# A graph layer in fp32 on eight cores: six of the eight loads of x and u wait for a chunk of the adjacency matrix

## The chip, the cores and the metric

The kernel runs on the 8 cores of one Trainium2 chip, every core with one eighth of the rows of the output. The time of a run is the device time of the slowest core, in microseconds (us). Three runs of the kernel before gave 123.72, 124.24 and 124.42 us, median 124.24 us. The profile and the trace are of one further execution, read on its slowest core, core 4, unless another is named.

## The reference, cut to what matters

```
keep   = (u >= 0.1)
x_drop = x * keep / 0.9
y      = x + adj @ x_drop        # adj: 8192 x 8192, x and u: 8192 x 64, all fp32
out    = (y - mean(y)) / sqrt(var(y) + 1e-5)     # over the 64 columns of each row
```

Nearly all of the data is adj: 268 MB, of which each core reads its own 1024 rows (33.6 MB) once. Each core also reads all of x and u (4.2 MB). A core writes 0.26 MB.

## The kernel before, in words

The 8192 columns of adj are cut into 64 tiles of 128, and the 1024 rows of a core into 8 blocks of 128. Host code lays the input out so that every transfer is one contiguous piece with 128 partitions.

**adj** comes in three groups (`GROUPS`, L34). Group 0 has four blocks and 16 chunks of 4 tiles (1024 KB each, 8 KB in each partition); group 1 has three blocks, 10 chunks of 6 tiles and one of 4 (1152 KB and 768 KB); group 2 has one block and 9 chunks of 12, 12, 11, 9, 7, 5, 4, 3 and 1 tiles. That makes 36 loads, and SyncE (SP in the profile) issues them in this order at L136. Group 0 and group 2 have room of their own. Group 1 is written over group 0's room, so ahead of each load of group 1 SP waits at L134 until enough chunks of group 0 are used: the semaphore `adj_used` has to stand at 2, 3, 4, 5, 6, 7, 8, 9, 11, 12 and 12 for the eleven loads. Each load has a semaphore of its own, `adj_loaded[group][chunk]`, which reaches 16 when it has landed. The loads are numbered 0 to 35 below, so that chunks 0 to 15 are group 0, load 16 is the first of group 1 and load 25 its last but one.

**x and u** come in 8 parts of 8 tiles (512 KB each, 4 KB in each partition: 8 tiles of x, then 8 tiles of u). ScalarE (ACT) issues all eight at L156, one behind the other, at the start of its program; each has a semaphore `xu_loaded[part]`. ACT's next work is the square root at L167 for the first group of rows.

**VectorE** (DVE) takes the parts in order (L219 to L229): it waits for the part, then two operations over 128x512 make `x_drop` in place of u (L223, L228), and `drop_ready` counts the finished parts. After the last part it turns to the end of each group: copy from PSUM (L234), the sum with x (L239), statistics (L246, L251), the reciprocal (L255) and the normalised rows (L260).

**TensorE** (PE) takes the chunks in order: it waits for the chunk (L197), in group 0 at each eighth tile also for the part of x and u (L201), and multiplies tile after tile with `x_drop` held as weights and up to 512 columns of adj moving (L174), two matmuls in the trace for each tile. Part p is first needed at tile 8p, which is the first tile of chunk 2p. After its last matmul on a chunk it raises `adj_used` (L209). The sum comes out transposed, and PE turns it back at L181; the last two chunks of group 2 are multiplied without that detour (L206).

**The end.** ACT stores the rows of groups 0 and 1 once the last chunk has landed (L162 to L164), SP the last block (L139), and SP waits for both (L141).

The order of the loads is thus set by two queues: SP's for adj and ACT's for x and u. The change touches `scalar_program` alone (L153 to L156). Its semaphores `adj_loaded[0][...]` are raised by the loads of L136.

Of the kernel before, what the change touches and what calls it, by code (L numbers as in the profile page):

```python
# [61 lines left out]
def build(nc, xu, adj, out):  # L62
# [4 lines left out]
    with ExitStack() as ctx:  # L67
# [6 lines left out]
        def sem(name):  # L74
            return ctx.enter_context(nc.semaphore(name))
# [19 lines left out]
        adj_loaded = [[sem(f"adj_loaded{g}_{i}") for i in range(len(counts))] for g, (_, counts) in enumerate(GROUPS)]  # L95
# [57 lines left out]
        def scalar_program(act):  # L153
            for part in range(PARTS):
                cols = slice(part * 2 * PART_TILES * D, (part + 1) * 2 * PART_TILES * D)
                act.dma_start(x_and_u[:, cols], xu[part]).then_inc(xu_loaded[part], 16)  # L156
            act.wait_ge(eps_ready, 1)
            for g, (blocks, _) in enumerate(GROUPS):
                if g == LAST:

                    act.wait_ge(normed_ready, LAST)
                    act.wait_ge(adj_loaded[LAST][-1], 16)  # L162
                    early = slice(0, FIRST_BLOCK[LAST] * D)
                    act.dma_start(out[:, early], normed[:, early]).then_inc(out_stored, 16)  # L164

                act.wait_ge(var_ready, g + 1)
                nc.scalar.activation(std[:, 0:blocks], mean_var[:, 0:blocks, 1], ACT.Sqrt,  # L167
                                     bias=eps[:]).then_inc(std_ready, 1)
# [97 lines left out]
        sync_program(nc.sync)  # L266
        gpsimd_program(nc.gpsimd)
        scalar_program(nc.scalar)
        tensor_program(nc.tensor)
        vector_program(nc.vector)  # L270
# [35 lines left out]
```

## Time and profile before

| | |
|---|---|
| median of 3 runs | 124.24 us (123.72 to 124.42) |
| the profiled execution's own time | 123.9 us |
| its span on core 4, the slowest | 122.6 us (120.8 to 122.6 over the cores) |
| busy: PE, DVE, ACT | 73.1, 16.1, 2.2 us |
| HBM read, written | 37.75 MB, 0.26 MB |
| mean rate over the span | 310 GB/s |

The span runs from the first to the last instruction of the program on a core; the profiled execution's own time is 1.3 us longer than it. Busy time is read by stage and not as a share of the whole: an engine with idle time in front of each piece of work is waiting, and the table of waits says for what. Two queues carry the loads: q1 is SP's, q10 is ACT's. The granted clock is 1.00 where TensorE runs at 2.4 GHz and 0.50 where it runs at 1.2 GHz; a stretch with a value in between had some of both.

### The profile page before, as it was taken

The page shows a single profiled execution, that of the slowest core. Times are in us where ns is not written, and L with a number is a line of the kernel's source. Part 1 is how long each engine was busy: PE and PEld are TensorE (multiplying, and loading weights), DVE is VectorE, ACT ScalarE, POOL GpSimd, SP SyncE. Part 2 cuts the span into 40 slices and gives each one's busy share as a digit, 9 for nine tenths or more (in the row PEclk, how much of TensorE's full clock was granted, in tenths as well). Part 3 has the DMA queues.
Part 4 walks back from the last instruction along what each step waited for, and adds up shares of the span by engine and source line. Part 5 has one row for each costly group of instructions (what it writes and reads, how often), then busy time and mean ns, then how long its engine had stood idle before and what let it go on. Part 6 is the DMA issues. An engine that isn't in the chain of part 4 may idle for free.

```text
span 122.6 us, 939 instructions; the slowest of 8 cores (120.8 to 122.6 us)
## 1 busy us (share of the span) xinstructions
PE 73.1 (60%) x402; PEld 27.4 (22%) x402; DVE 16.1 (13%) x48; ACT 2.2 (2%) x4; POOL 1.1 (1%) x8
## 2 busy tenths in 40 slices
PE   0004846496177556566666678829765466976890
PEld 0001101011012011111111125203222122274790
DVE  0003123023123020000000114300000000053003
ACT  0000000000000000000000001300000000000000
POOL 3000000000000000000000000000000000000000
PEclk9999998559955899999999999985999999999999
DMA  3999999999999999999999999999999999999611
GB/s 72 278 273 305 321 307 333 334 356 361 330 354 342 335 345 345 347 337 342 329 347 347 322 352 346 349 331 328 340 331 316 312 355 341 344 344 324 247 43 55
DMA packets 6627, 38.06 MB, mean 310 GB/s; under 512 B 864, under 2 KB 1248, under 8 KB 3296
## 3 DMA queue, kind: packets, MB, share of 16 engines
q1 hardware_dynamic: 5328, 33.59, 81.8%
q10 hardware_dynamic: 1296, 4.42, 11.0%
q8 instruction: 3, 0.05, 0.1%
HBM read 37.75 MB, written 0.26 MB: 310 GB/s over the span
## 4 chain that ended last, share of the span: by engine, by line
DMA 57%; SPq 34%; PE 5%; issue 1%; DVE 1%; ACT 0%
DMA adj_ring<-adj_chunks 57%; SPq L136 34%; PE acc L174 4%; PE back L206 1%; DVE normed L260 0%; ACT std L167 0%; DVE stats L246 0%; PE back L181 0%; DVE mean_var L251 0%; DVE rstd L255 0%
## 5 line engine op out<-in xcount | busy, mean ns | idle before, releaser
L174 PE MATMUL acc<-adj_ring,x_and_u 128*64 128x512 f32 (+2 forms) x376 | 69.8, 509 | 45.8 <-DMA adj_ring<-adj_chunks 34.9
L174 PEld LDWEIGHTS acc<-adj_ring,x_and_u 128*64 128x64 f32 x376 | 24.3, 145 | 89.9 <-DMA adj_ring<-adj_chunks 59.5
L223 DVE SCALAR_TENSOR_TENSOR x_and_u<-x_and_u 128x512 f32<-128x512 f32 x8 | 5.5, 693 | 34.6 <-DMA x_and_u<-xu 34.6
L234 DVE COPY acc_sb<-acc 128x512 f32<-128x512 f32 (+2 forms) x3 | 1.5, 514 | 61.8 <-PE acc L174 61.8
L228 DVE TENSOR_SCALAR x_and_u<-x_and_u 128x512 f32<-128x512 f32 x8 | 3.4, 427 | 0.3
L181 PE MATMUL back<-twofold,acc_sb 128*128 128x64 f32 x16 | 2.4, 281 | 0.7 <-DVE acc_sb L234 0.7
L167 ACT ACT_TABLE_LOAD x1 | 1.3, 1283 | 76.1 <-DVE mean_var L251 76.1
L181 PEld LDWEIGHTS back<-twofold,acc_sb 128*128 128x128 f32 x16 | 2.0, 191 | 2.0 <-DVE acc_sb L234 1.4
L260 DVE TENSOR_SCALAR normed<-summed,mean_var,rstd 128x64 f32<-128x64 f32 x7 | 1.7, 310 | 0.1
L167 ACT ACTIVATE std<-mean_var,eps 128x4 f32<-128x4 f32 (+2 forms) x3 | 0.9, 296 | 42.2 <-DVE mean_var L251 42.2
L239 DVE TENSOR_TENSOR summed<-back,x_and_u 128x256 f32<-128x256 f32 (+1 forms) x2 | 0.8, 392 | 4.7 <-PE back L181 4.7
L206 PE MATMUL back<-x_and_u,adj_ring 128*128 128x64 f32 x8 | 1.3, 281 | 0.0
L246 DVE BATCH_NORM_STATS2 stats<-summed 128x6 f32<-128x64 f32 x7 | 1.1, 215 | 0.1
L206 PEld LDWEIGHTS back<-x_and_u,adj_ring 128*128 128x128 f32 x8 | 1.0, 191 | 0.2 <-DMA adj_ring<-adj_chunks 0.2
L251 DVE BATCH_NORM_AGGREGATE mean_var<-stats 128x2 f32<-128x6 f32 x8 | 0.9, 161 | 0.1
L255 DVE RECIPROCAL rstd<-std 128x4 f32<-128x4 f32 (+2 forms) x3 | 0.5, 173 | 2.4 <-ACT std L167 2.4
L194 PE MATMUL back<-x_and_u,identity 128*128 128x64 f32 x2 | 0.4, 275 | 0.0
L246 DVE BATCH_NORM_STATS2 stats<-back 128x6 f32<-128x64 f32 x1 | 0.2, 233 | 0.9 <-PE back L206 0.9
L260 DVE TENSOR_SCALAR normed<-back,mean_var,rstd 128x64 f32<-128x64 f32 x1 | 0.3, 345 | 0.0
L151 POOL TENSOR_TENSOR twofold<-identity 128x64 f32<-128x64 f32 x1 | 0.3, 318 | 0.1
L194 PEld LDWEIGHTS back<-x_and_u,identity 128*128 128x128 f32 x2 | 0.3, 192 | 0.0
L147 POOL TENSOR_SCALAR_AFFINE_SELECT identity<-identity 128x128 f32<-128x128 f32 x1 | 0.3, 292 | 0.2 <-POOL identity L145 0.2
(6 smaller groups left out, 0.7 us busy)
## 6 DMA issues: line engine op xcount, KB each, us to landing
adj_ring<-adj_chunks SPq DMA_DIRECT2D x16, 1024.0 KB, 37.5
adj_ring<-adj_chunks SPq DMA_DIRECT2D x10, 1152.0 KB, 37.3
x_and_u<-xu ACTq DMA_DIRECT2D x8, 512.0 KB, 23.7
adj_ring<-adj_chunks SPq DMA_DIRECT2D x3, 768.0 KB, 35.3
adj_ring<-adj_chunks SPq DMA_DIRECT2D x1, 704.0 KB, 34.2
adj_ring<-adj_chunks SPq DMA_DIRECT2D x1, 576.0 KB, 32.4
adj_ring<-adj_chunks SPq DMA_DIRECT2D x1, 448.0 KB, 30.0
adj_ring<-adj_chunks SPq DMA_DIRECT2D x1, 320.0 KB, 28.4
```

The lines of the kernel that those rows point to most:

```text
L136: sp.dma_start(adj_ring[:, at:at + width], block).then_inc(adj_loaded[g][i], 16)
L167: nc.scalar.activation(std[:, 0:blocks], mean_var[:, 0:blocks, 1], ACT.Sqrt, bias=eps[:]).then_inc(std_ready, 1)
L174: return nc.tensor.matmul(acc[g][half * D:(half + 1) * D, 0:cols], drop_tile(t), adj_ring[:, at:at + cols], start=first, stop=last)
L181: last = nc.tensor.matmul(back[g][:, b * D:(b + 1) * D], acc_sb[:, b * P:(b + 1) * P], twofold[:], start=(g < LAST), stop=(g < LAST))
L206: last = nc.tensor.matmul(back[g][:, 0:D], adj_ring[:, column:column + P], drop_tile(t), start=False, stop=(t == TILES - 1))
L223: nc.vector.scalar_tensor_tensor(out=x_and_u[:, u_cols], in0=x_and_u[:, u_cols], scalar=P_DROP, in1=x_and_u[:, x_cols], op0=ALU.is_ge, op1 ...
L228: nc.vector.tensor_scalar(x_and_u[:, u_cols], x_and_u[:, u_cols], 1.0 / (1.0 - P_DROP), None, ALU.mult).then_inc(drop_ready, 1)
L234: nc.vector.tensor_copy(acc_sb[:, 0:blocks * P], acc[g][:, 0:blocks * P]).then_inc(acc_copied, 1)
L239: nc.vector.tensor_tensor(rows, back[g][:, 0:blocks * D], x_tile(FIRST_BLOCK[g], blocks), ALU.add).then_inc(sum_ready, 1)
L246: last = nc.vector.bn_stats(stats[:, b, :], rows[:, b * D:(b + 1) * D])
L251: last = nc.vector.bn_aggr(mean_var[:, b, :], stats[:, b, :])
L260: last = nc.vector.tensor_scalar(normed[:, block * D:(block + 1) * D], rows[:, b * D:(b + 1) * D], mean_var[:, b, 0:1], rstd[:, b:b + 1], ...
```

## The change

ScalarE puts a wait ahead of each load of x and u from part 2 on. Part p waits until chunk 2p - 4 of group 0 has landed, that is the chunk four places ahead of chunk 2p, at which PE first needs part p. The chunks waited for are 0, 2, 4, 6, 8 and 10. Parts 0 and 1 are issued at once, as before. Nothing else changes: the same transfers, sizes, buffers and order within each queue.

```diff
         def scalar_program(act):
             for part in range(PARTS):
                 cols = slice(part * 2 * PART_TILES * D, (part + 1) * 2 * PART_TILES * D)
+                if part >= 2:
+
+                    act.wait_ge(adj_loaded[0][2 * part - 4], 16)
                 act.dma_start(x_and_u[:, cols], xu[part]).then_inc(xu_loaded[part], 16)
             act.wait_ge(eps_ready, 1)
```

## Rows read from the trace of the kernel before

**Rows 1.** Windows: stretch, length, busy time and count by engine, PEclk, DMA share, GB/s.

```profile
0.00:2.10 2.10, 0.00 (x0) 0.00 (x0) 0.00 (x0) 0.00 (x0) 1.05 (x8) 1.00 0.02 4
2.10:5.00 2.90, 0.00 (x0) 0.00 (x0) 0.00 (x0) 0.00 (x0) 0.00 (x0) 1.00 0.94 267
5.00:8.00 3.00, 0.00 (x0) 0.00 (x0) 0.00 (x0) 0.00 (x0) 0.00 (x0) 1.00 0.98 239
12.00:20.00 8.00, 4.49 (x16) 0.95 (x14) 1.36 (x3) 0.00 (x0) 0.00 (x0) 1.00 1.02 327
20.00:42.00 22.00, 14.28 (x40) 2.97 (x36) 5.35 (x10) 0.00 (x0) 0.00 (x0) 0.69 1.00 343
46.00:112.00 66.00, 44.69 (x254) 16.82 (x252) 5.91 (x27) 1.88 (x3) 0.00 (x0) 0.97 1.00 338
```

**Rows 2.** Waits over the whole span: who waited for whom, us, times, longest.

```profile
PEld acc L174 <- DMA adj_ring<-adj_chunks: 59.5, 29, 3.8
PE acc L174 <- DMA adj_ring<-adj_chunks: 34.9, 27, 2.9
DVE x_and_u L223 <- DMA x_and_u<-xu: 34.6, 8, 9.5
```

**Rows 3.** The chain that ended last, two of its pieces: start, us, what.

```profile
30.52 37.61 DMA adj_ring<-adj_chunks
...
82.69 32.44 DMA adj_ring<-adj_chunks
```

**Rows 4.** Timeline of PE: the two turn-backs and the last stretch of L174.

```profile
73.42 1.10 PE L181 MATMUL back<-twofold,acc_sb 128*128 128x64 f32 x8
...
108.09 0.88 PE L181 MATMUL back<-twofold,acc_sb 128*128 128x64 f32 x6 [0.74 <-DVE acc_sb L234]
...
115.17 3.25 PE L174 MATMUL acc<-adj_ring,x_and_u 128*64 128x128 f32 x50 [0.41 <-DMA adj_ring<-adj_chunks]
```

**Rows 5.** Windows of L174 alone: stretch, length, PE, PEld, PEclk, DMA share, GB/s.

```profile
68.10:109.00 40.90, 26.55 (x136) 9.15 (x136) 0.96 1.00 337
109.00:115.10 6.10, 4.59 (x70) 3.86 (x70) 1.00 0.96 326
115.10:118.40 3.30, 3.23 (x50) 2.93 (x50) 1.00 0.20 72
```

**Rows 6.** DMA queues in the stretch 20 to 42 us: packets, MB, share of 16 engines.

```profile
q1 hardware_dynamic: 701, 5.10, 67.7%
q10 hardware_dynamic: 674, 2.44, 32.7%
```

**Rows 7.** Timeline, first matmul of chunks 2, 7, 8 and 15, and DVE's start on part 2.

```profile
19.61 2.84 PE L174 MATMUL acc<-adj_ring,x_and_u 128*64 128x512 f32 x8 [2.93 <-DMA adj_ring<-adj_chunks]
19.76 0.69 DVE L223 SCALAR_TENSOR_TENSOR x_and_u<-x_and_u 128x512 f32<-128x512 f32 x1 [3.70 <-DMA x_and_u<-xu]
...
42.51 1.94 PE L174 MATMUL acc<-adj_ring,x_and_u 128*64 128x512 f32 x8 [1.28 <-DMA adj_ring<-adj_chunks]
...
45.73 1.94 PE L174 MATMUL acc<-adj_ring,x_and_u 128*64 128x512 f32 x8 [1.29 <-DMA adj_ring<-adj_chunks]
...
68.17 1.94 PE L174 MATMUL acc<-adj_ring,x_and_u 128*64 128x512 f32 x8 [1.53 <-DMA adj_ring<-adj_chunks]
```

**Rows 8.** The loads of x and u (L156): issue ns min/median/max, first and last start; then landing.

```profile
L156 ACTq DMA_DIRECT2D x_and_u<-xu x8: 402/580/1389, 0.7 to 5.4; - x8
...
DMA to landing us min/median/max: 8.8/23.7/37.2
```

**Rows 9.** Timeline, first matmuls of chunks 4, 6, 11, 12 and 14.

```profile
28.74 1.94 PE L174 MATMUL acc<-adj_ring,x_and_u 128*64 128x512 f32 x8 [1.12 <-DMA adj_ring<-adj_chunks]
...
37.67 3.56 PE L174 MATMUL acc<-adj_ring,x_and_u 128*64 128x512 f32 x8 [1.62 <-DMA adj_ring<-adj_chunks]
...
55.40 1.94 PE L174 MATMUL acc<-adj_ring,x_and_u 128*64 128x512 f32 x8 [1.43 <-DMA adj_ring<-adj_chunks]
...
58.48 1.94 PE L174 MATMUL acc<-adj_ring,x_and_u 128*64 128x512 f32 x8 [1.14 <-DMA adj_ring<-adj_chunks]
...
64.70 1.94 PE L174 MATMUL acc<-adj_ring,x_and_u 128*64 128x512 f32 x8 [1.24 <-DMA adj_ring<-adj_chunks]
```

**Rows 10.** Costliest groups: DVE's two operations on each part (busy, mean ns | idle before).

```profile
L223 DVE SCALAR_TENSOR_TENSOR x_and_u<-x_and_u 128x512 f32<-128x512 f32 x8 | 5.5, 693 | 34.6 <-DMA x_and_u<-xu 34.6
...
L228 DVE TENSOR_SCALAR x_and_u<-x_and_u 128x512 f32<-128x512 f32 x8 | 3.4, 427 | 0.3
```

**Rows 11.** Timeline, ACT's first instruction after its loads.

```profile
76.13 1.28 ACT L167 ACT_TABLE_LOAD   x1 [76.13 <-DVE mean_var L251]
```

**Rows 12.** Timeline of SP: the issues of loads 17, 21 and 25 (start, us).

```profile
34.88 9.65 SPq L136 DMA_DIRECT2D adj_ring<-adj_chunks  x1
...
52.94 2.52 SPq L136 DMA_DIRECT2D adj_ring<-adj_chunks  x1
...
61.43 8.99 SPq L136 DMA_DIRECT2D adj_ring<-adj_chunks  x1
```

**Rows 13.** Timeline of ACT and SP, the loads issued within the first 6 us.

```profile
0.73 5.35 ACTq L156 DMA_DIRECT2D x_and_u<-xu  x8
...
0.74 5.81 SPq L136 DMA_DIRECT2D adj_ring<-adj_chunks  x9
```

**Rows 14.** Timeline of PE, one chunk of group 1 at either level of the clock.

```profile
77.70 2.16 PE L174 MATMUL acc<-adj_ring,x_and_u 128*64 128x384 f32 x12 [0.60 <-DMA adj_ring<-adj_chunks]
...
82.19 3.70 PE L174 MATMUL acc<-adj_ring,x_and_u 128*64 128x384 f32 x12 [2.33 <-DMA adj_ring<-adj_chunks]
```

## The prediction

> **What bounds the kernel now.** I first read the kernel in stretches [rows 1]. From 2.10 us on the 16 DMA engines are busy for 0.94 to 1.02 of the time, in the stage with both queues (20 to 42 us, 343 GB/s) as in the stage with adj alone (46 to 112 us, 338 GB/s), while PE is busy for 14.28 of 22 us and 44.69 of 66 us. Next the waits [rows 2]: PE and its weight loads wait for chunks of adj, up to 3.8 us at a time, and DVE for parts of x and u. The chain of waits says the same: its two longest pieces, 37.61 and 32.44 us, are adj loads in flight [rows 3]. So the time is bytes over rate up to about 115 us, and behind it a tail in which PE has 3.25 us of small matmuls [rows 4]. The last stretch moves only 72 GB/s, with PE busy for 3.23 of 3.30 us [rows 5].
>
> Then the sharing of the two queues [rows 6]. Between 20 and 42 us q1 has 701 packets and 5.10 MB, q10 has 674 and 2.44 MB: they take turns packet by packet, one of 8 KB against one of 4 KB. Hence a chunk (1024 KB) and a part (512 KB) land together: PE starts chunk 2 at 19.61, DVE starts part 2 at 19.76 [rows 7]. Part p therefore lands beside chunk p, but is first used at chunk 2p. That is what the change alters: what comes first, not how much comes.
>
> **The price of a chunk and a part.** With both queues a chunk takes (42.51 - 19.61) / 5 = 4.58 us; with adj alone (68.17 - 42.51) / 8 = 3.21 us [rows 7]. A part thus costs the adj queue 1.37 us, wherever it is sent.
>
> **The change part by part.** *Part 2* waits for chunk 0. The first part has landed 8.8 us after its issue at 0.7 [rows 8], chunk 0 at about the same moment, and part 1 then has some 5 us to go on the same queue. So the issue of part 2 comes before q10 is empty, and nothing moves. *Part 3* waits for chunk 2, which lands with part 2 at 19.6: from here q10 has pauses. The DMA engines show a share of 0.02 until 2.10 us after loads issued at 0.7 [rows 1, 8], so 1.4 us pass from an issue to its first bytes; a part then takes 4.58 us, 6.0 us in all.
>
> Landing of chunk n after the change: 19.6 + 3.21 (n - 2) + 1.37 for each part sent since. That gives 27.4 for chunk 4 (now 28.74), 35.2 for chunk 6 (37.67), 43.0 for chunk 8 (45.73), 50.8 for chunk 10, 58.6 for chunk 12 (now 58.48) [rows 7, 9]. The chunks in the middle come up to 2.7 us earlier, and by chunk 12, when parts 3 to 7 have all paid their 1.37, the two schedules have met again. Nothing is left over at chunk 15 or later.
>
> *Is a part late?* Parts 3, 4, 5, 6 and 7 land at 25.6, 33.4, 41.2, 49.0 and 56.8, and DVE adds 0.69 + 0.43 = 1.12 us [rows 10]. They are needed at 35.2, 43.0, 50.8, 58.6 and 64.7 (chunk 14, [rows 9]). The least margin is 64.7 - 56.8 - 1.1 = 6.8 us. Cost: 0.
>
> *The six waits and moved issues on ACT* cost 402 to 1389 ns each [rows 8]. Behind them stands only ACT's next work at 76.13 us [rows 11], and the last issue comes at 50.8 us, so 25 us cover them. If that cover were gone, the square root of group 0 would be late, and even that has until the end of group 1.
>
> *SP's queue.* It has no new wait. Its own waits for `adj_used` are met sooner or at the same time. The nearest is that of load 25: issued at 61.43 [rows 12] for the use of chunk 11, which PE starts at 55.40 and ends at 57.34 [rows 9], 4.1 us ahead, with some ten loads still in flight. Cost: 0.
>
> *The rate.* Joint and single traffic run at 343 and 338 GB/s [rows 1]. The same parts ride beside the same number of adj bytes as before, later; if all advantage of the joint stage were lost, 22 us would grow by 1.5%, 0.3 us. The upper gain is in the start: 267 GB/s from 2.10 to 5.00, 239 from 5 to 8 and 327 from 12 to 20 us, against 343 [rows 1]. By (343 - rate) / 343 that is 0.64 + 0.91 us up to 8 us, and 0.37 us from 12 to 20. I take 0 for both, since the share of busy engines is as high there as elsewhere, and of the 17 issues of the first 6 us (9 of SP, 8 of ACT, [rows 13]) 11 remain.
>
> *The tail* after 115 us has the same chunks, matmuls and clock: 0. **Sum:** 123.9 us (the profiled execution, span 122.6 and 1.3 around it) + 0. The median of the runs is 0.3 us above that execution, so I state 124.2 us. What this measurement can tell from no change is about 0.5%, 0.6 us.
>
> **Rivals.**
> (a) *Faster: the crowded start.* ACT's eight issues run beside SP's from 0.7 to about 6 us and stretch to 1389 ns [rows 8]; the rate falls to 239 GB/s right there [rows 1]. If issuing is what depresses the rate, six issues fewer give back between a third of 1.55 us (0.5) and all of it. Against: the bytes of 11 loads are queued long before, and the rate is still 327 at 12 to 20 us, after the burst. Middle value 1.0 us: 123.2 us. Chance 0.12.
> (b) *Slower: ACT's issue is held behind SP's.* SP's issues are long because its queue is full: load 17 takes 9.65 us, load 25 takes 8.99 [rows 12]. ACT's loads were all out before the first long one, so this trace does not show an ACT issue beside a blocked one. Held once, part 5 would be issued at 44.5 (34.88 + 9.65) instead of 35.2 and be ready at 44.5 + 6.0 + 1.1 = 51.6, against chunk 10 at 50.8: 0.8 us late, and PE regains 3.21 - 1.94 = 1.27 us with each chunk. Held all the time, ACT gets its turn when SP waits for PE: PE stands at chunk 6, `adj_used` at 6, and load 21 wants 7, just where SP now issues at 52.94 [rows 12]. Part 3 would be ready at 60. From there PE still has nine chunks of 1.94, then 26.55, 1.10 + 0.88 and 4.59 us [rows 4, 5, 9], in all 50.6, and is done by 111, before the 115 us that the bytes need; parts 4 to 7 at 4.58 us each hold chunk 14 until 60 + 4 x 4.58 = 78.3, and 78.3 + 1.94 + 26.55 + 1.98 + 4.59 = 113.4. So it decides from the point at which PE resumes later than 64 us, or if two chunks fall to 3.70 instead of 2.16 us [rows 14] and eat the 1.7 us left. Its price then is about 3 us: 127 us. Chance 0.06.
> (c) *Slower: the start of each late load is exposed.* If the engines idled for 1.4 us at each of six issues, 8.4 us would be lost: 132.6 us. Against: adj alone keeps the share at 1.00 [rows 1]. Chance 0.02. The Trainium skill (DMA: Bandwidth & Descriptors, Rules for kernel authors) speaks against the change here: issue a transfer early and wait for it late, so that its fixed cost of about 2.0 us is overlapped; six of these exposed would make it 12 us, and it is the share of 1.00 with adj alone that decides against it.
> (d) *Nothing moves at all.* If q10 were never empty, because each wait is met before the part ahead has landed, even the middle would be as before. For parts 3 to 7 the working above says otherwise. 124.2 us. Chance 0.04.
>
> **How the numbers follow.** The forecast (chunks earlier in the middle, same end) has 0.76. Inside it and (d), 0.80 together, scatter and the 0.3 us of rate put some 0.05 beyond either bound. Faster: 0.12 + 0.05 = 0.17. Slower: 0.06 + 0.02 + 0.04 = 0.12. Same: 0.71. The range goes from case (a) at 123.1 up to 125.0, which takes in the lost 0.3 us and the highest of the runs with scatter; cases (b) and (c) and the full 1.55 us lie outside, less than 2 in 10.
>
> **What would show it.** Right: PE starts chunk 2 at the same time, chunk 6 near 35 and chunk 8 near 43 us, chunk 12 as before near 58.5; q10 shows traffic until 55 to 57 us instead of 43; the waits of DVE for parts grow, those of PE for parts stay at the first; the DMA share stays near 1.00, and the last chunk lands within 0.5 us of now. (a) shows as a higher rate from 2 to 8 us. (b) shows as ACT issues of several us and PE waiting for L228 at chunk 6, 10 or 14. (c) shows as a share under 1.00. A joint rate that depends on which of x, u or adj comes when would be wrong of me in the sum itself.

## The result and the profile after

| | before | after |
|---|---|---|
| median (lowest to highest) | 123.64 us (123.23 to 124.66), 22 runs | 124.03 us (123.58 to 125.21), 22 runs |
| ratio | | 1.0040, 95% interval 1.0021 to 1.0058 |
| profiled execution, span | 123.9, 122.6 us | 123.84, 122.5 us |

The changed kernel is slower by 0.4%, some 0.5 us. That is inside the half per cent that the prediction called no change and inside its range, but the interval is clear of 1.000, so "no difference" was not right. The two profiled executions differ by 0.06 us the other way: the difference of the medians cannot be read from one profile of each, and the experiments go by many runs. Slow executions, with the cores of one die longer at a lower clock or a time over 1.5% above the fastest of the same kernel, are left out of the times and means below (two of the kernel before beside each of the last two groups of four kernels, one each of e3_two_ahead and e10_quarters_start).

The middle of the kernel did nearly what was forecast. These are rows of the timeline of the changed kernel on core 4 (start, us, engine), PE at chunks 2, 4, 6, 8, 10 and 12 and DVE at parts 2, 3 and 7:

```profile
20.01 2.50 PE L177 MATMUL acc<-adj_ring,x_and_u 128*64 128x512 f32 x8 [3.16 <-DMA adj_ring<-adj_chunks]
20.36 0.69 DVE L226 SCALAR_TENSOR_TENSOR x_and_u<-x_and_u 128x512 f32<-128x512 f32 x1 [4.15 <-DMA x_and_u<-xu]
...
26.80 1.94 PE L177 MATMUL acc<-adj_ring,x_and_u 128*64 128x512 f32 x8 [1.22 <-DMA adj_ring<-adj_chunks]
30.24 0.69 DVE L226 SCALAR_TENSOR_TENSOR x_and_u<-x_and_u 128x512 f32<-128x512 f32 x1 [8.73 <-DMA x_and_u<-xu]
...
34.70 2.01 PE L177 MATMUL acc<-adj_ring,x_and_u 128*64 128x512 f32 x8 [0.24 <-DMA adj_ring<-adj_chunks]
...
42.06 1.94 PE L177 MATMUL acc<-adj_ring,x_and_u 128*64 128x512 f32 x8 [1.63 <-DMA adj_ring<-adj_chunks]
...
50.53 1.94 PE L177 MATMUL acc<-adj_ring,x_and_u 128*64 128x512 f32 x8 [2.34 <-DMA adj_ring<-adj_chunks]
...
57.61 2.56 PE L177 MATMUL acc<-adj_ring,x_and_u 128*64 128x512 f32 x8 [1.93 <-DMA adj_ring<-adj_chunks]
61.61 0.69 DVE L226 SCALAR_TENSOR_TENSOR x_and_u<-x_and_u 128x512 f32<-128x512 f32 x1 [8.69 <-DMA x_and_u<-xu]
...
64.26 0.19 PEld L177 LDWEIGHTS acc<-adj_ring,x_and_u 128*64 128x64 f32 x2 [0.82 <-DMA adj_ring<-adj_chunks]
```

Chunks 4, 6 and 8 start 1.9, 3.0 and 3.7 us earlier than in [rows 7, 9], chunk 12 only 0.9. The last row is PE's weight load for chunk 14, which needs part 7. Part 7 is ready at 61.61 + 0.69 + 0.43 = 62.7, 1.5 us ahead of it; the chunk itself is what PE waited for there. The waits of the changed kernel on core 4 say so for all parts: PE waits for DVE's line once, for part 0, as before. The other seven cores also have one such wait each.

```profile
PEld acc L177 <- DMA adj_ring<-adj_chunks: 58.2, 31, 4.0
DVE x_and_u L226 <- DMA x_and_u<-xu: 53.5, 8, 10.0
...
PE acc L177 <- DVE x_and_u L231: 11.3, 1, 11.3
```

**The lead of ScalarE's late loads.** The first fence below has the loads of x and u at L159 of the changed kernel (issue ns, then landing), the second two issues of its timeline, the third q1 and q10 from 20 to 24 us and the fourth the same from 24 to 28 us (packets, MB, share):

```profile
L159 ACTq DMA_DIRECT2D x_and_u<-xu x8: 334/335/456, 0.7 to 50.5; - x8
...
DMA to landing us min/median/max: 9.2/10.0/13.9
```

```profile
19.99 0.34 ACTq L159 DMA_DIRECT2D x_and_u<-xu  x1
17.27 6.90 SPq L136 DMA_DIRECT2D adj_ring<-adj_chunks  x2
```

```profile
q1 hardware_dynamic: 178, 1.33, 95.6%
q10 hardware_dynamic: 1, 0.00, 0.0%
```

```profile
q1 hardware_dynamic: 132, 0.95, 73.8%
q10 hardware_dynamic: 102, 0.42, 27.6%
```

The issue of part 3 takes 0.34 us at 19.99 and looks finished, yet q10 has one packet until 24 and 102 in the 4 us behind. SP's two issues of the second row end at 17.27 + 6.90 = 24.17, so it looks as if they held it. But for part 5 ScalarE issues at 34.68, beside a single issue of SP that lasts from 32.48 to 41.57. Rows for both, then the queues from 36.5 to 38.4 and from 38.4 to 40.4 us:

```profile
34.68 0.34 ACTq L159 DMA_DIRECT2D x_and_u<-xu  x1
32.48 9.09 SPq L136 DMA_DIRECT2D adj_ring<-adj_chunks  x1
```

```profile
q1 hardware_dynamic: 91, 0.69, 101.4%
```

```profile
q1 hardware_dynamic: 66, 0.43, 71.4%
q10 hardware_dynamic: 55, 0.23, 28.6%
```

Q10 starts at about 38.5, 3.8 us after the issue and 3 us ahead of the end of SP's. So the wait is some 4 us whatever SP's issue does. The same reading on all eight cores of the changed kernel, e4_after_again and e6_free_four gives 3.4 to 4.2 us wherever a part is issued into an empty q10. It was 1.4 us at the start, with both queues empty [rows 1, 8]. A part then needs nearly 6 us more, and lands 10.0 us after its issue in the median, not 6.0.

The end of the kernel has not changed. The first fence has rows of the changed kernel's timeline, its first matmuls of L209 and SP's store, and the second the same two of the kernel before:

```profile
118.28 0.88 PE L209 MATMUL back<-x_and_u,adj_ring 128*128 128x64 f32 x6
...
121.02 0.35 SPq L139 DMA_DIRECT2D out<-normed  x1
```

```profile
118.35 0.88 PE L206 MATMUL back<-x_and_u,adj_ring 128*128 128x64 f32 x6
...
121.10 0.35 SPq L139 DMA_DIRECT2D out<-normed  x1
```

From one to the other it is 2.74 us, before 2.75, so what moves a core's end is when its last chunks land. The windows of the changed kernel on core 4, for the last five stretches of [rows 1], have the DMA share and the rate in their last two columns:

```profile
2.10:5.00 2.90, 0.00 (x0) 0.00 (x0) 0.00 (x0) 0.00 (x0) 0.00 (x0) 1.00 0.89 267
5.00:8.00 3.00, 0.00 (x0) 0.00 (x0) 0.00 (x0) 0.00 (x0) 0.00 (x0) 1.00 0.98 206
12.00:20.00 8.00, 4.69 (x16) 1.01 (x12) 1.12 (x2) 0.00 (x0) 0.00 (x0) 1.00 1.01 336
20.00:42.00 22.00, 14.64 (x48) 3.46 (x48) 3.36 (x6) 0.00 (x0) 0.00 (x0) 0.84 1.00 344
46.00:112.00 66.00, 45.15 (x242) 16.62 (x244) 8.15 (x31) 1.88 (x3) 0.00 (x0) 0.92 0.99 337
```

On this core nothing stands out: 344 against 343 GB/s from 20 to 42 us. A difference appears only in the mean of all eight cores, and in several kernels of each kind.

### The profile page after: what moved, and what is told of

Its sections match the earlier page's. It is cut to its first block, busy times and chain, and to the rows that moved or that the text cites. A ratio compares the mean times of both kernels' runs of the same rounds, so it can differ in the third digit from the quotient of the medians.

```text
span 122.5 us, 939 instructions; the slowest of 8 cores (120.4 to 122.5 us)
## 1 busy us (share of the span) xinstructions
PE 73.9 (60%) x402; PEld 27.6 (23%) x402; DVE 16.1 (13%) x48; ACT 2.2 (2%) x4; POOL 1.1 (1%) x8
## 4 chain that ended last, share of the span: by engine, by line
DMA 58%; SPq 34%; PE 4%; issue 1%; DVE 1%; ACT 0%
DMA adj_ring<-adj_chunks 58%; SPq L136 34%; PE acc L177 3%; PE back L209 1%; DVE normed L263 0%; ACT std L170 0%; DVE stats L249 0%; PE back L184 0%; DVE mean_var L254 0%; DVE rstd L258 0%
## 5 line engine op out<-in xcount | busy, mean ns | idle before, releaser
L209 PE MATMUL back<-x_and_u,adj_ring 128*128 128x64 f32 x8 | 1.3, 281 | 0.0
L209 PEld LDWEIGHTS back<-x_and_u,adj_ring 128*128 128x128 f32 x8 | 1.0, 191 | 0.2 <-DMA adj_ring<-adj_chunks 0.2
```

Of the source, the lines that this page charges most:

```text
L209: last = nc.tensor.matmul(back[g][:, 0:D], adj_ring[:, column:column + P], drop_tile(t), start=False, stop=(t == TILES - 1))
```

## The experiments

The theories carry letters in the expectations. E: the added instructions cost. B: parts come late and hold PE. A: bytes of x and u that don't run at the start cost rate. D: each late start of the second queue beside SP's full one costs. S: it costs that x and u come in separate stretches. The 0.08 us for each late start, and the reading that a part starts when SP's long issue ends, are of the time at which they were written; the second fell with the rows just shown.

Sixteen kernels ran, four at a time on one chip beside the kernel before. "Later by" is the mean over the runs of a kernel minus that of the kernel before on the same chip, in us with its standard error: first of the slowest core's time, then of the mean end over the eight cores (from the spans that every run lists). Their difference says how much further than before the slowest core lies behind the mean. The four kernels of a group share one set of runs of the kernel before, so their rows are not independent. The last two columns are the mean of the eight cores' rates in one profile, from 8 to 20 and from 20 to 42 us; the kernel before has 322.6 and 343.4 there.

| kernel | loads of parts 2 to 7 | ratio, 95% interval | slowest later by | mean later by | 8 to 20 | 20 to 42 GB/s |
|---|---|---|---|---|---|---|
| e1_met_wait | start | 1.0025, 0.9997 to 1.0053 | 0.24 ± 0.15 | 0.12 ± 0.07 | 324.5 | 343.9 |
| e8_met_again | start | 0.9991, 0.9962 to 1.0021 | 0.04 ± 0.15 | -0.08 ± 0.06 | 324.1 | 344.1 |
| e5_free_start | start | 0.9992, 0.9964 to 1.0019 | -0.05 ± 0.15 | 0.05 ± 0.04 | 324.5 | 343.0 |
| e16_start_again | start | 1.0012, 0.9983 to 1.0040 | 0.11 ± 0.13 | 0.04 ± 0.08 | 318.5 | 340.2 |
| the change | six, one at a time | 1.0040, 1.0021 to 1.0058 | | | 329.4 | 340.0 |
| e4_after_again | six, one at a time | 1.0042, 1.0013 to 1.0072 | 0.41 ± 0.14 | 0.31 ± 0.08 | 329.6 | 337.2 |
| e6_free_four | six, one at a time | 1.0028, 1.0001 to 1.0054 | 0.41 ± 0.12 | 0.21 ± 0.05 | 329.4 | 336.6 |
| e14_four_again | six, one at a time | 1.0039, 1.0014 to 1.0063 | 0.49 ± 0.11 | 0.18 ± 0.06 | 323.0 | 335.4 |
| e7_free_late | six, 49 to 90 us | 1.0036, 1.0006 to 1.0066 | 0.40 ± 0.16 | 0.38 ± 0.09 | 329.8 | 344.1 |
| e3_two_ahead | six, parts late | 1.0063, 1.0032 to 1.0094 | 0.66 ± 0.17 | 0.24 ± 0.05 | 328.4 | 341.6 |
| e2_sp_order | six, SP's queue | 1.0009, 0.9987 to 1.0032 | 0.10 ± 0.12 | 0.24 ± 0.06 | 327.8 | 337.2 |
| e12_free_sp_order | six, SP's queue | 1.0014, 0.9995 to 1.0032 | 0.11 ± 0.10 | 0.13 ± 0.06 | 326.4 | 338.6 |
| e15_sp_order_again | six, SP's queue | 1.0019, 0.9992 to 1.0045 | 0.28 ± 0.10 | 0.29 ± 0.06 | 327.5 | 336.5 |
| e9_free_burst | one late burst | 1.0017, 0.9989 to 1.0046 | 0.24 ± 0.16 | 0.06 ± 0.05 | 327.6 | 340.8 |
| e13_burst_again | one late burst | 1.0019, 0.9991 to 1.0046 | 0.21 ± 0.13 | 0.16 ± 0.06 | 324.9 | 339.6 |
| e11_quarters_spaced | 24 pieces, spaced | 1.0049, 1.0023 to 1.0074 | 0.54 ± 0.15 | 0.48 ± 0.07 | 323.8 | 337.2 |
| e10_quarters_start | 24 pieces, start | 1.0468, 1.0420 to 1.0516 | 5.57 ± 0.31 | 5.03 ± 0.23 | 301.0 | 287.2 |

**Do the wait instructions cost anything?** The same six waits on a semaphore that stands from the first us on.

```diff
-                    act.wait_ge(adj_loaded[0][2 * part - 4], 16)
+                    act.wait_ge(eps_ready, 1)
```

> Parts 2 to 7 wait for a semaphore that stands since the first us (eps_ready), so the six wait instructions are there and no load moves. Theory A (later traffic of x and u costs rate or order): as the kernel before, ratio 1.000 within 0.002. Rival E (the six added instructions, or the program's changed length, cost the 0.4%): 1.004. Landing of chunks 4, 6, 8 as before: about 28.7, 37.6, 42.5 us.

> e1_met_wait once more, whose interval of 0.9997 to 1.0053 left open whether the six wait instructions alone cost something. If they don't (A, B, D): 1.000. If they do (E): 1.003 to 1.004, and both results together are then clear of 1.000.

1.0025 left it open. The mean of the two is 1.0008, and its error (about 0.002 either side, from the two intervals) leaves 1.004 out: the waits are not the whole of the effect. That they cost nothing at all is not shown.

**Is the effect there at all?** The changed kernel once more.

> The changed kernel itself, once more on this chip beside the others: 1.002 to 1.006 by the first measurement. Its profile gives a second set of landings for all cores; if the difference sits in the loads behind chunk 12, they land 0.3 to 0.6 us later than before in this one too.

1.0042, so it repeats. The mean end over the cores is 0.31 us later. Whether it sits behind chunk 12 can't be read from one profile: the kernels that load at the start differ from one another by as much there.

**What does PE pay if parts do come late?**

```diff
-                    act.wait_ge(adj_loaded[0][2 * part - 4], 16)
+                    act.wait_ge(adj_loaded[0][2 * part - 2], 16)
```

> As the changed kernel, with each part issued when the chunk two places ahead has landed instead of four. A part took about 10 us from issue to landing in the changed kernel, a pair of chunks comes in 7.8, so PE waits for parts some 3 to 4 us at chunks 6, 8, 10, 12 and 14. Theory B (PE held by late parts is what costs): clearly more than 1.004, near 1.01. If held PE is regained behind chunk 14 and later traffic alone costs (A): 1.004 to 1.006. If only the count of late issues matters (D): 1.004.

On core 6 of e3_two_ahead the table of waits has this row for PE's matmuls:

```profile
PE acc L177 <- DVE x_and_u L231: 31.9, 6, 10.9
```

Five waits beyond the first make 31.9 - 10.9 = 21.0 us of held PE, 4.2 each. The ratio is 1.0063, against 1.0042 for the change on the same chip, with intervals that overlap widely. The mean end over the cores is 0.24 us later, no more than the 0.31 of the change. So of 21 us nearly all is regained: PE needs 1.94 us for a chunk that comes every 3.2. Held PE is not what costs the change, which holds none.

**The transfers alone.** In the next kernels PE multiplies with parts 0 and 1 only, DVE prepares only these, and SP waits for the other six before its last store, so that the six loads are there and nobody depends on them.

```diff
-        drop_tile(t)
+        drop_tile(t % 16)
...
-            for i in range(PARTS):
+            for i in range(2):
```

> PE multiplies every tile of adj with x and u of parts 0 and 1 (tile t with tile t mod 16) and DVE works on these two parts alone, so parts 2 to 7 are loaded and never used; what this leaves out is the dropout of 48 tiles. Their loads are issued at the start, as before the change. It is the base for the two runs beside it, which differ from it in the place of these six loads alone. All theories: 0.998 to 1.001, since DVE's 8.9 us lie beside other work and the bytes are the same.

> As e5_free_start with the six waits of the change: part p issued when chunk 2p - 4 has landed, and nobody waits for parts 2 to 7 before the end. If the place or the late issue of the loads costs by itself (A, D): 1.004 against e5_free_start. If the 0.4% comes by way of PE or DVE (B: parts held, DVE's later work, another pattern of TensorE's clock): 1.000 against it.

Here are all cores of e5_free_start, and behind them all cores of e6_free_four, in the stretch 20 to 42 us (length; PE, PEld, DVE, ACT and POOL busy; clock, DMA share, GB/s):

```profile
20.00:42.00 22.00, 12.64 (x40) 2.81 (x40) 0.00 (x0) 0.00 (x0) 0.00 (x0) 0.84 1.00 344
20.00:42.00 22.00, 12.99 (x38) 2.79 (x36) 0.00 (x0) 0.00 (x0) 0.00 (x0) 0.77 1.00 346
20.00:42.00 22.00, 11.44 (x38) 2.58 (x36) 0.00 (x0) 0.00 (x0) 0.00 (x0) 0.84 1.00 344
20.00:42.00 22.00, 13.22 (x40) 2.87 (x36) 0.00 (x0) 0.00 (x0) 0.00 (x0) 0.77 0.99 340
20.00:42.00 22.00, 13.24 (x42) 2.85 (x40) 0.00 (x0) 0.00 (x0) 0.00 (x0) 0.79 0.98 344
20.00:42.00 22.00, 13.69 (x40) 2.75 (x34) 0.00 (x0) 0.00 (x0) 0.00 (x0) 0.67 0.99 342
20.00:42.00 22.00, 12.26 (x38) 2.62 (x36) 0.00 (x0) 0.00 (x0) 0.00 (x0) 0.77 0.99 341
20.00:42.00 22.00, 12.92 (x40) 2.80 (x36) 0.00 (x0) 0.00 (x0) 0.00 (x0) 0.77 1.00 343
```

```profile
20.00:42.00 22.00, 12.51 (x50) 3.31 (x48) 0.00 (x0) 0.00 (x0) 0.00 (x0) 0.94 0.99 338
20.00:42.00 22.00, 13.65 (x48) 2.98 (x44) 0.00 (x0) 0.00 (x0) 0.00 (x0) 0.85 0.98 335
20.00:42.00 22.00, 14.31 (x44) 3.33 (x44) 0.00 (x0) 0.00 (x0) 0.00 (x0) 0.77 0.99 337
20.00:42.00 22.00, 12.99 (x48) 3.01 (x44) 0.00 (x0) 0.00 (x0) 0.00 (x0) 0.89 1.00 335
20.00:42.00 22.00, 12.74 (x48) 3.29 (x48) 0.00 (x0) 0.00 (x0) 0.00 (x0) 0.94 0.98 340
20.00:42.00 22.00, 14.72 (x50) 3.55 (x48) 0.00 (x0) 0.00 (x0) 0.00 (x0) 0.81 0.99 337
20.00:42.00 22.00, 12.49 (x48) 2.90 (x44) 0.00 (x0) 0.00 (x0) 0.00 (x0) 0.92 0.99 337
20.00:42.00 22.00, 12.62 (x49) 3.07 (x48) 0.00 (x0) 0.00 (x0) 0.00 (x0) 0.92 0.98 334
```

Every core of the second kernel is at or below 340 GB/s, every core of the first at or above it. The times differ by 0.46 ± 0.16 us. So the effect of the change comes back with neither PE nor DVE depending on the parts: it is in the transfers.

The low rate does not fill the stretch. Core 6 of e5_free_start, and behind it core 6 of e6_free_four, from 20 to 25 and from 25 to 42 us:

```profile
20.00:25.00 5.00, 2.19 (x10) 0.56 (x8) 0.00 (x0) 0.00 (x0) 0.00 (x0) 0.85 0.97 336
25.00:42.00 17.00, 10.07 (x32) 2.05 (x30) 0.00 (x0) 0.00 (x0) 0.00 (x0) 0.74 1.00 343
```

```profile
20.00:25.00 5.00, 3.39 (x16) 0.77 (x12) 0.00 (x0) 0.00 (x0) 0.00 (x0) 1.00 0.94 314
25.00:42.00 17.00, 9.10 (x32) 2.13 (x32) 0.00 (x0) 0.00 (x0) 0.00 (x0) 0.90 1.01 344
```

Over eight cores and all kernels of a kind, the five that load at the start have 342.1 GB/s from 20 to 25 us, the four with six late loads 319.8 and the three in SP's order 314.7. Here the share of busy DMA engines falls as well, from 0.997 to 0.965 and 0.951. From 25 to 42 us the rates are 343.1, 342.5 and 344.2: nothing is lost there. And on both sides of the 20 to 42 us the late loads are ahead: from 8 to 20 us, and from 42 to 46 us with 354.7 against 338.7 GB/s. The last two columns of the table are therefore pieces of a swing and not a lasting loss.

**Does the place matter?**

```diff
-                    act.wait_ge(adj_loaded[0][2 * part - 4], 16)
+                    place = 2 * part + 8
+                    act.wait_ge(adj_loaded[0][place] if place < 16 else adj_loaded[1][place - 16], 16)
```

> As e6_free_four with each wait twelve chunks later (loads 12, 14, 16, 18, 20 and 22), from 57 to 92 us instead of 9 to 50. If traffic of x and u costs more the later it runs (A): well above e6_free_four, 1.008 or more. If each late issue beside SP's full queue costs the same wherever it stands (D): as e6_free_four, 1.004. If neither: 1.000 against e5_free_start.

1.0036: no more than in the middle, so the slowest core's time does not grow with the delay. Its mean end is 0.38 ± 0.09 us later, which is not told from the 0.21 ± 0.05 of e6_free_four. On core 0, the slowest, it issues the six parts between 49.4 and 89.5 us. From 20 to 42 us, where it carries adj alone, it has 344.1 GB/s, as much as the kernels with joint traffic there, so what is lost is not an advantage of joint traffic. And the rate is not low where its late parts run: 338.6 GB/s from 50 to 90 us, against 338.4 in e5_free_start. Its lowest stretch, 42 to 48 us with 328.6 against 345.9, lies ahead of them.

**One queue or two?** SP issues parts 2 to 7 itself, part p right behind chunk 2p - 2, in the full kernel (e2) and in the one with unused parts (e12, e15); ScalarE issues parts 0 and 1 alone.

```diff
                     sp.dma_start(adj_ring[:, at:at + width], block).then_inc(adj_loaded[g][i], 16)
+                    if g == 0 and i % 2 == 0 and 4 <= i + 2 <= 14:
+                        part = (i + 2) // 2
+                        ...
+                        sp.dma_start(x_and_u[:, cols], xu[part]).then_inc(xu_loaded[part], 16)
```

> Parts 2 to 7 are issued by SP in its own queue, part p right behind chunk 2p - 2, with no waits; only parts 0 and 1 stay with ScalarE. The order of the bytes is near that of the changed kernel, but no load of ScalarE is issued beside a full SP queue, and the two queues run jointly only until some 14 us. If the order of the bytes costs the 0.4% (A): 1.004. If the second queue beside the full one costs it (D: each of the six parts starts about 4 us behind its issue, when SP's long issue ends): 1.000 or below. Chunk 8 would start near 43 us, chunk 12 near 58.

> e2_sp_order with parts 2 to 7 never used: SP issues part p in its own queue right behind chunk 2p - 2, so no second queue runs behind some 14 us. If the order of the bytes costs (A): 1.003 to 1.004, and with e2_sp_order (1.0009) the pooled result is clear of 1.000. If it takes the second queue beside the full one (D): 1.000.

> e12_free_sp_order once more: six stretches of x and u in SP's own queue. S: 1.001 to 1.003 against e16_start_again, mean end over the cores 0.15 to 0.25 us later. D (it takes the second queue): 1.000.

The mean ratio is 1.0014, with about 0.0013 either side: less than the change, and barely clear of nothing. The mean end over the cores is later by 0.24, 0.13 and 0.29 us, as much as with six late loads on ScalarE's queue (0.31, 0.21, 0.18), and the rate from 20 to 42 us is as low. D alone, by which this kernel would have cost nothing, falls by the mean end; by the slowest core alone that would be weak. What differs is the slowest core: it lies no further behind the mean than before (-0.13, -0.01, 0.02 us, from the longest and the mean span of every run), against 0.11, 0.23 and 0.33 with ScalarE's late loads in e4, e6 and e14. But e7_free_late, also with six of them, has 0.03, and e3_two_ahead 0.43.

**One stretch or six?** All six parts issued when chunk 4 has landed.

```diff
-                    act.wait_ge(adj_loaded[0][2 * part - 4], 16)
+                    act.wait_ge(adj_loaded[0][4], 16)
```

> As e6_free_four (parts 2 to 7 loaded and never used), but all six are issued at once when chunk 4 has landed: one late start instead of five pauses of the second queue, with joint traffic from some 31 to 55 us. If each late start costs (D, about 0.08 us each of the 0.46 between e6_free_four and e5_free_start): near 1.001. If it costs that the bytes of x and u do not run at the start (A): 1.003 to 1.004.

> e9_free_burst once more: parts 2 to 7 unused, all six issued when chunk 4 has landed. S (stretches cost): as e16_start_again, within 0.001. A (off the start costs): as e14_four_again, 1.003 to 1.004 against e16_start_again.

> e6_free_four once more: parts 2 to 7 unused, issued one at a time as in the change. All theories but chance: 1.003 to 1.004 against e16_start_again, and the mean end over the cores 0.2 to 0.3 us later. If it comes out at 1.000, the effect sits in PE or DVE after all.

> e5_free_start once more, the base: parts 2 to 7 unused, issued at the start. All theories: 0.999 to 1.001 against the kernel before.

The burst comes out between the two, 1.0017 and 1.0019, and neither interval tells it from 1.000 or from 1.004. Its mean end (0.06, 0.16) is between too. Its rate from 20 to 42 us says little, since its parts run only from some 28 us on. The base and the six loads repeat: 0.38 ± 0.14 us apart on this chip, 0.46 ± 0.16 on the one before. S against A stays open.

**More late starts.** Each of parts 2 to 7 in four pieces of 32 partitions, once all at the start and once one piece at the landing of each of loads 0 to 23.

```diff
+                    for quarter in range(4):
+                        rows = slice(quarter * 32, quarter * 32 + 32)
+                        act.wait_ge(...)                      # e11 alone
+                        act.dma_start(x_and_u[rows, cols], xu[part][rows]).then_inc(xu_loaded[part], 16)
```

> As e5_free_start, with each of parts 2 to 7 loaded in four pieces of 32 partitions, all issued at the start: same bytes and the same 4 KB rows in 24 loads. Base for e11_quarters_spaced. All theories: 0.999 to 1.002.

> The 24 pieces of e10_quarters_start, one issued at the landing of each of loads 0 to 23. The bytes of x and u are spread over the whole stream. If each late start of the second queue costs 0.08 us (D): 24 of them, 1.9 us, 1.015 against e10_quarters_start. If the place of the bytes alone costs (A): 1.004. If neither: 1.000.

The base missed by far: 5.6 us slower. It is no base, and the pair cannot be compared. Against the kernel before, 24 late starts cost 1.0049, not 1.015: a fixed price of 0.08 us for each late start falls. Their mean end, 0.48 ± 0.07 us, is later than with six, but not four times as late, and how much of it is due to the small pieces can't be told.

## Why the prediction was right or wrong

- *What bounds the kernel, and the order in the middle:* right. Forecast starts of chunks 4, 6, 8, 10 and 12 were 27.4, 35.2, 43.0, 50.8 and 58.6; they are 26.80, 34.70, 42.06, 50.53 and 57.61 on core 4. One step was off: part 7 lands at 61.61, behind chunk 12, so not all parts had paid their 1.37 us by then.
- *A late part lands 6.0 us after its issue:* wrong, 10.0 in the median. The 1.4 us from issue to first bytes were read off two empty queues; beside a filled one they are 4, and the transfer is longer than 4.58 too. The least margin was not 6.8 but 1.5 us on this core. It was enough, and by luck rather than by the working: 4 us more were missing in it and 1.5 were left.
- *Six issues on ACT, SP's queue, the tail:* no cost seen (issues of 334 to 456 ns; e1 and e8 leave out 1.004; 2.74 us from the first matmuls of L209 to the store, as before).
- *The rate, taken as 0:* this is the step that failed. It rested on the same share of busy engines and on the same bytes beside each other, and it gave the late order no price. The runs show one: with the same bytes and the same tail, the mean end over the cores is 0.31, 0.21 and 0.18 us later in e4, e6 and e14 (errors of 0.05 to 0.08), 0.23 us on average, and with nobody depending on the six parts the slowest core's time still grows by 0.46 ± 0.16 and 0.38 ± 0.14 us. The traces show where the stream differs, but not the sum. From 20 to 25 us 5 x 22.3 / 342.1 = 0.33 us are lost, and there the share of busy engines is not the same either (0.965 against 0.997). From 8 to 20 us 12 x 5.0 / 322.8 = 0.19 us are gained, and from 42 to 46 us 4 x 16.0 / 338.7 = 0.19. Over the whole of 2.1 to 112 us the late loads have 332.6 GB/s against 333.0, some 0.13 us, but single profiles of one kind lie between 331.2 and 334.0. So the later end is shown by the runs, and the rates only agree with it. The prediction had a bound of 0.3 us for a lost advantage of joint traffic. The size is near, but the mechanism is another, since adj alone runs at 344.1 GB/s in that stretch of e7_free_late.
- *The other half* of the 0.4 to 0.5 us is that the slowest core lies further behind the mean, 0.22 us in those three kernels. With the loads at the start the same difference is 0.07 us and in SP's queue -0.04. Each has an error of some 0.06 us, and e7_free_late with 0.03 doesn't fit, so this half is suggested and not shown, and why a late second queue should make the cores less even was not found.
- *Rivals.* (a) is excluded: with six issues of ScalarE fewer at the start the rate from 5 to 8 us is 206 on this core, not above the 239 before, and the mean of eight cores from 2.1 to 8 us is 258.8 against 263.2. (b) is excluded as a mechanism: the late start is the same beside a short and a long issue of SP, and its price does not come, since PE held by e3_two_ahead regains what it loses, as (b) itself worked out. (c) named exposed starts with idle engines: its sign, a share under 1.00, does show from 20 to 25 us, but the 0.03 that are missing there are 0.2 us and not 8.4, they are there in SP's order too, and the price is not per start. The Trainium skill (DMA: Bandwidth & Descriptors, Rules for kernel authors) says to issue early and wait late, so that the fixed cost is overlapped. Its direction agrees with these runs, its reason is not what they show, since no wait was exposed. The 12 us of the prediction are an estimate from the about 2.0 us which the same page of the Trainium skill has in another section (Anatomy of one DMA, for DMAs issued from GpSimd); the runs show 0.4 to 0.5 us. (d) is excluded, since the middle did move.
- *The chances.* "Within 0.5%" at 0.71 holds by the number, 0.4%, but the forecast was of no change, and the change is a small loss that 22 runs tell from none. That it stayed within 0.5% is luck: the sum had no term for it, and 0.4 to 0.5 us are more than the 0.3 us that the working allowed for the rate. The working's lower end of 123.1 should be 123.2 by its own case (a); nothing hangs on it.

Open remains what in the transfers costs: that x and u come in separate stretches, or that they are not at the start. Both orders with six stretches cost, the single late burst sits between, and the intervals don't decide. Open is also why the DMA engines are less busy from 20 to 25 us in both orders.

## What to carry to other kernels

Where the transfers are the bound, a wait that only reorders loads did not gain at the end, though chunks came up to 3.7 us earlier in the middle. Whether it costs is a question of the rate, and the busy share of the DMA engines doesn't answer it: the share is 1.02 at 287 GB/s in e10_quarters_start. A rate over one stretch doesn't answer it either, as a loss there can be made up on both sides of it: look at neighbouring stretches, at the whole, and at many runs. Queueing the small side loads at the start was best here, and where they came later, the main queue's order cost less than the second queue (1.0014 against 1.0037 on average). A late load from the second queue beside the running stream of adj needed more lead than one at the start: 4 us to its first bytes instead of 1.4, and 10 to its landing.

## What was not expected

An issue that takes 0.34 us in the trace and moves hardly a packet for 4 us, where the same load at the start needed 1.4; what it waits for was not found. And the size of the loss in e10_quarters_start: 24 loads of 32 partitions at the start, with the bytes and rows of six loads of 128 partitions, cost 5.6 us, though the same pieces spaced out cost 0.5. Windows of e10_quarters_start on core 3:

```profile
8.00:20.00 12.00, 5.62 (x16) 1.34 (x16) 2.24 (x4) 0.00 (x0) 0.00 (x0) 1.00 1.02 305
20.00:42.00 22.00, 12.64 (x40) 2.91 (x40) 0.00 (x0) 0.00 (x0) 0.00 (x0) 0.84 1.03 291
...
58.00:112.00 54.00, 36.27 (x186) 12.24 (x182) 3.26 (x15) 1.58 (x2) 0.00 (x0) 0.99 1.00 340
```

The engines are fully busy at 291 GB/s while the pieces run, and back at 340 behind them. Why pieces that follow one another lower the rate and spaced ones hardly do was not tried.
